# Ternary weights made on GpSimd and ScalarE during stage 3, and the first tile of stage 4 started within stage 3's end

## What was changed

- The ternary weights are made in stage 3, in 128 pieces of 128x512: GpSimd does two tensor_scalar operations on a piece (times 1/scale plus a large constant that rounds; then clamp), ScalarE takes the constant off and writes fp8, and the piece goes to a buffer in HBM. The two fp8 weight tiles are read back at the end of stage 3. `slots` puts 26 pieces beside tile 0, 36 beside tile 1, and 23, 23 and 20 beside the last three.
- The first h tile of stage 4 starts behind stage 3's last mean; the last norm, the roundings of tiles 3 and 4 and the column sums of w2 are slotted between its groups.
- In stage 3 one visit per tile takes all logarithms and exponentials; the doubling of x is folded into the output addition on VectorE, the rounding's add moves from ScalarE to GpSimd, and the buffers between ScalarE and VectorE become three. The output groups wait for each gate chunk by itself.
- In a stage 3 tile, even and odd tokens lie in two halves, so the gate's second tap works on contiguous columns.
- In stage 4 the multiplication of c by its scale goes from VectorE to GpSimd.

```diff
-    nc = bass.Bass("TRN2", target_bir_lowering=False)
+    nc = bass.Bass("TRN2", target_bir_lowering=False, dynamic_dma_scratch_size=8192)
...
+    wq8 = nc.dram_tensor("wq8", [128, 2 * DCH * DH], F8).ap()
...
-            xqb = [sb(s2, f"xqb{i}", [128, ST], BF16) for i in range(2)]
+            rg.append(sb(s2, "rg2", [128, ST], F32))
...
+            wring = [sb(s2, f"wring{i}", [128, 512], F32) for i in range(4)]
+            w8 = [sb(s2, f"w8{i}", [128, 512], F8) for i in range(2)]
...
+        def scalar_ln_second(e, t):
+            ev = LNE["2", t]
+            d = ln_rs(ev)
             e.wait_ge(S["p3rd"], 2 * t + 1)
             if t:
+                e.wait_ge(S["p3m2"], DCH * t)
                 e.wait_ge(S["p3xn"], DCH * t)
+            e.activation(d[:], vr[:], AF.Ln, bias=eps_ln[:]).then_inc(S["p3l"], 1)
+            e.wait_ge(S["p3l"], ev + 1)
+            e.activation(d[:], d[:], AF.Exp, scale=-0.5).then_inc(S["p3rs"], 1)
             e.activation(r3[:], vr[:], AF.Ln).then_inc(S["p3ra"], 1)
+            e.wait_ge(S["p3ra"], 4 * t + 1)
+            e.activation(r3[:], r3[:], AF.Exp, scale=0.5).then_inc(S["p3ra"], 1)
 
         def vector_rms_ratio(e, t):
-            e.wait_ge(S["p3ra"], 4 * t + 1)
-            e.tensor_tensor(r3[:], r3[:], ln_lsb(LNE["2", t])[:], ALU.subtract).then_inc(S["p3rd"], 1)
+            e.wait_ge(S["p3ra"], 4 * t + 2)
+            e.wait_ge(S["p3rs"], t + 1)
+            e.tensor_tensor(r3[:], r3[:], ln_rs(LNE["2", t])[:], ALU.mult).then_inc(S["p3rd"], 1)
 
...
-            e.tensor_tensor(xn[:, ch * ST:(ch + 1) * ST], Xc(ch, t * ST, (t + 1) * ST), r3[:],
+            e.tensor_tensor(halves(xn[:, ch * ST:(ch + 1) * ST]), paired(Xc(ch, t * ST, (t + 1) * ST)), paired(r3[:]),
                             ALU.mult).then_inc(S["p3xn"], 1)
 
...
+                if ch:
+                    gpsimd_x_integer(e, t, ch - 1)
+            gpsimd_x_integer(e, t, DCH - 1)
+
+        def gpsimd_x_integer(e, t, ch):
             e.wait_ge(S["x3qm"], DCH * t + ch + 1)
-            e.activation(xs, xs, AF.Copy, bias=MAGIC).then_inc(S["x3mg"], 1)
+            e.tensor_scalar(Xq(ch, t), Xc(ch, t * ST, (t + 1) * ST), MAGIC, MAGIC, ALU.add,
+                            ALU.subtract).then_inc(S["x3mg"], 1)
 
...
+        def slots():
+
+            out, i = {}, 0
+            for t in range(NT):
+                for j in range(40):
+                    if j < 32:
+                        n = int((j >= 11 and j % 3 < 2, j % 4 < 3)[t]) if t < 2 else int(
+                            j in (7, 8, 9, 10, 18, 26, 27, 28, 29, 30, 31))
+                    else:
+                        n = 2 if j >= 34 else 0
+                    n = min(n, 128 - i)
+                    out[t, j] = range(i, i + n)
+                    i += n
...
+        def wq_load(e, i):
+            if i >= 4:
+                e.wait_ge(S["p4wa"], i - 3)
+            if i < 64:
+                src = io["w1T"].rearrange("(c p) w -> p c w", p=128)[:, i % 8, (i // 8) * 512:(i // 8 + 1) * 512]
+            else:
+                src = io["w2T"].rearrange("(c p) w -> p c w", p=128)[:, (i - 64) // 2, (i % 2) * 512:(i % 2 + 1) * 512]
+            e.dma_start(wring[i % 4][:], src).then_inc(S[f"wl{i % 4}"], 16)
+
+        def wq_store(e, i):
+            e.wait_ge(S["p4wa"], i + 1)
+            e.dma_start(wq8[:, wq_at(i):wq_at(i) + 512], w8[i % 2][:]).then_inc(S[f"wo{i % 2}"], 16)
+
+        def gpsimd_wq(e, i):
+            w = wring[i % 4]
+            if i == 0:
+                e.wait_ge(S["p4ws"], 3)
+            e.wait_ge(S[f"wl{i % 4}"], 16 * (i // 4 + 1))
+            k = 4 + i // 64
+            e.tensor_scalar(w[:], w[:], wsc[:, k:k + 1], MAGIC, ALU.mult, ALU.add).then_inc(S["p4wb"], 1)
+            e.wait_ge(S["p4wb"], 2 * i + 1)
+            e.tensor_scalar(w[:], w[:], MAGIC + 1.0, MAGIC - 1.0, ALU.min, ALU.max).then_inc(S["p4wb"], 1)
+
+        def scalar_wq(e, i):
+            e.wait_ge(S["p4wb"], 2 * i + 2)
+            if i >= 2:
+                e.wait_ge(S[f"wo{i % 2}"], 16 * (i // 2))
+            e.activation(w8[i % 2][:], wring[i % 4][:], AF.Copy, bias=-MAGIC, saturate=False).then_inc(S["p4wa"], 1)
+
+        def wq_reload(e, m):
+            for k in range(2):
+                e.wait_ge(S[f"wo{k}"], 16 * 32 * (m + 1))
+            e.wait_ge(S["p3mm"], 40 * (NT - 1) + 16 * (m + 1))
+            e.dma_start((w1q, w2q)[m][:], wq8[:, m * DCH * DH:(m + 1) * DCH * DH]).then_inc(S[f"p4w{m + 1}"], 16)
+
         def p3_sync(e):
-            for t in range(3):
-                sync_x_spill(e, t)
-                if t:
-                    sync_x_out(e, t - 1)
-            sync_x_spill(e, 3)
-            e.wait_ge(S["p3mm"], 40 * NT)
-            for i in range(8):
+            for i in range(4):
                 wq_load(e, i)
-            sync_x_spill(e, 4)
-            sync_x_out(e, 2)
-            for t in (3, 4):
-                sync_x_out(e, t)
+            for t in range(NT):
+                for j in range(40):
+                    for i in PIECE[t, j]:
+                        wq_store(e, i)
+                        if i + 4 < 128:
+                            wq_load(e, i + 4)
+                    if t >= 2 and j == 39:
+                        sync_x_out(e, t - 2)
+                    if t == NT - 1 and j == 24:
+                        wq_reload(e, 0)
 
...
         def p3_gpsimd(e):
-            for t in range(3):
-                gpsimd_n3(e, t)
-                gpsimd_x_mult(e, t)
-            gpsimd_n3(e, 3)
+            for t in range(NT):
+                for j in range(40):
+                    if t and j == 36:
+                        gpsimd_n3(e, t - 1)
+                        gpsimd_x_spill(e, t - 1)
+                    if t >= 2 and j == 19:
+                        gpsimd_x_mult(e, t - 2)
+                    for i in PIECE[t, j]:
+                        gpsimd_wq(e, i)
             gpsimd_n3(e, 4)
+            gpsimd_x_spill(e, 4)
             gpsimd_x_mult(e, 3)
             gpsimd_x_mult(e, 4)
 
...
-                    if j == 32:
-                        e.wait_ge(S["p3gd"], 32 * (t + 1))
                     bank3_wait(e, G)
                     if j < 32:
                         for ch in range(DCH):
...
+                            if oc == 0:
+                                e.wait_ge(S["p3gd"], 32 * t + 17 + kc)
...
+        def scalar_excursion(e, t):
+            if t:
+                scalar_ln_third(e, t - 1, 0)
+            if t + 1 < NT:
+                scalar_ln_second(e, t + 1)
+            if t:
+                scalar_ln_third(e, t - 1, 1)
+            if t + 1 < NT:
+                scalar_rms_rest(e, t + 1)
 
...
-                e.scalar_tensor_tensor(gch[:, 1::2], vch[:, 0:ST - 1:2], pe[:, occ:occ + 1], gch[:, 1::2],
+                e.scalar_tensor_tensor(gch[:, ST // 2:ST], vch[:, 0:ST // 2], pe[:, occ:occ + 1], gch[:, ST // 2:ST],
                                        ALU.mult, ALU.add).then_inc(S["p3gd"], 1)
...
+                for oc in range(DCH):
+                    vector_oe(e, t, oc)
+                    for ch in norm[3 * oc:3 * oc + 3]:
+                        vector_ln_scale(e, t + 1, ch)
+                        if ch == 1:
                             vector_rms_ratio(e, t + 1)
+                    if oc >= 3:
+                        for ch in norm[3 * (oc - 3):3 * (oc - 3) + 3]:
+                            vector_xn(e, t + 1, ch)
+                    if t >= 2:
+                        for ch in range(2 * oc - 8, 2 * oc - 6) if norm else (oc,):
+                            if ch >= 0:
+                                vector_x_round(e, t - 2, ch)
+
+        def vector_tail(e, i):
+            if i == 0:
+                vector_x_max(e, 3)
+            if i == 2:
+                vector_ln_var(e, LNE["3", NT - 1])
+            if 2 <= i < 6:
+                vector_ln_sub(e, LNE["3", NT - 1], 2 * (i - 2))
+                vector_ln_sub(e, LNE["3", NT - 1], 2 * (i - 2) + 1)
+            if i in (4, 10):
+                vector_x_scale(e, 3 + (i - 4) // 6)
+            if i == 8:
+                vector_x_max(e, 4)
+            if i == 17:
+                vector_x_ends(e, 4)
+            for t, a in ((3, 11), (4, 18)):
+                if a <= i < a + 4:
+                    vector_x_round(e, t, 2 * (i - a))
+                    vector_x_round(e, t, 2 * (i - a) + 1)
 
...
-            for i in range(8, 64):
-                wq_load(e, i)
+            wq_reload(e, 1)
             p4_load(e, 1)
+            for t in (3, 4):
+                sync_x_out(e, t)
+            stream_done(e)
             p4_residual_load(e, 0)
-            e.wait_ge(S["p4wq"], 64)
...
-            if t == 0 and hc % 8 == 0:
-                e.wait_ge(S["p4wq"], hc + 8)
+            if t == 0 and hc == 0:
+                e.wait_ge(S["p4w1"], 16)
+                e.wait_ge(S["p3oe"], DCH * NT)
...
+                    if s == 0 and i == 9:
+                        scalar_c_scale(e, 0)
```

(108 more changed lines are left out.)

355 lines of the change are left out of this document (134 added, 221 removed), and 4 rows, old and new, of the table SEMS.

## What the kernel has to compute

```python
# layer 1, mixer (stage 3): n is the batch axis of 2, so the Toeplitz mix has two taps
xn = x / (norm(x) * 1024 ** -0.5 + 1e-8)
u = silu(xn @ Wu.T + bu)                 # 1024 -> 2048
v = silu(xn @ Wv.T + bv)
o = u * toeplitz(zero, pos, v)           # o[1] also takes pos * v[0]
x = layernorm(x + (o @ Wo.T + bo + x))

# layer 1, feed-forward (stage 4)
def act_quant(x):
    scale = 127.0 / clip(max(abs(x), axis=-1), 1e-5)
    return clip(round(x * scale), -128, 127) / scale
def weight_quant(w):
    scale = 1.0 / clip(mean(abs(w)), 1e-5)
    return clip(round(w * scale), -1, 1) / scale
h = act_quant(x) @ weight_quant(w1).T    # 1024 -> 4096
h = silu(depthwise_conv1d(h))            # 3 taps along the sequence
x = layernorm(x + act_quant(h) @ weight_quant(w2).T)
```

## Baseline

| | us |
|---|---|
| median of 3 runs | 2101.22 |
| the profiled execution, device time | 2107.72 |
| its span on the slowest core (core 5) | 2105.9 |
| spans of the 8 cores | 2075.7 to 2105.9 |
| TensorE busy in matmuls | 1530.0 (73%) |
| VectorE busy | 1216.6 (58%) |
| ScalarE busy | 1023.1 (49%) |
| GpSimd busy | 448.7 (21%) |

### Profiler output for the unedited kernel

The page is one execution under the profiler, slowest core; times in us unless marked ns, Lnnn a source line. Parts: engine busy times, 40 slices in busy tenths (PEclk is TensorE's granted clock), DMA queues, the critical chain, the costliest instruction groups (busy, mean ns, idle before and its releaser), DMA issues.

```text
span 2105.9 us, 28263 instructions; the slowest of 8 cores (2075.7 to 2105.9 us)
## 1 busy us (share of the span) xinstructions
PE 1530.0 (73%) x8772; PEld 832.8 (40%) x8772; DVE 1216.6 (58%) x1810; ACT 1023.1 (49%) x1579; POOL 448.7 (21%) x345
## 2 busy tenths in 40 slices
PE   0854465878889798988888798114555899999995
PEld 0653332434344354544444354012113454545552
DVE  0322147667687676555465663346776968686742
ACT  1002213777587565626354534227774646565641
POOL 1323512022221300000111111343430020202024
PEclk9876656889899899999989899556766999999997
DMA  9998785467756995600101010506662000111012
GB/s 240 159 175 174 151 180 122 108 162 188 250 184 186 236 233 96 120 1 1 33 1 33 17 33 17 160 32 217 190 206 61 17 1 1 33 49 42 24 40 87
DMA packets 96370, 224.32 MB, mean 107 GB/s; under 512 B 9184, under 2 KB 45536, under 8 KB 92256
## 3 DMA queue, kind: packets, MB, share of 16 engines
q1 hardware_dynamic: 73936, 159.67, 25.3%
q0 software_dynamic: 15712, 53.86, 15.5%
q10 hardware_dynamic: 6576, 9.00, 2.1%
HBM read 238.43 MB, written 29.48 MB: 127 GB/s over the span
## 4 chain that ended last, share of the span: by engine, by line
PE 38%; DVE 17%; DMA 15%; ACT 13%; issue 12%; POOL 2%; DVEq 1%; ACTq 1%; POOLq 0%; SPq 0%
PE p4pm L1800 10%; DMA sbf<-sTe_i 5%; PE psm L1485 5%; PE psm L916 4%; PE psm L894 4%; PE psm L1480 3%; DVE p4acc L1892 3%; ACT p4acc L2031 3%; ACT p4c L2038 2%; DMA wst<-w2T_i 2%; DMA mtab<-mtab_i 2%; DMA xqd<-xqb 2%; PE p4pm L1788 2%; DMA xbin<-xpre_i 2%; PE psvar L881 2%
## 5 line engine op out<-in xcount | busy, mean ns | idle before, releaser
L1788 PE MATMUL p4pm<-p4xq,p4w1q 128*128 128x416 bf16 (+1 forms) x1280 | 271.1, 369 | 122.9 <-DVE p4acc L1892 92.1
L1892 DVE SCALAR_TENSOR_TENSOR p4acc<-p4pm,cwm,p4acc 128x412 f32<-128x412 f32 (+1 forms) x320 | 186.1, 637 | 82.5 <-ACT p4acc L2031 82.4
L1788 PEld LDWEIGHTS p4pm<-p4xq,p4w1q 128*128 128x128 fp8e4 x1280 | 126.9, 104 | 265.3 <-issue 194.0
L1800 PE MATMUL p4pm<-p4ch,p4w2q 128*128 128x412 f16 (+1 forms) x1280 | 226.8, 336 | 0.0
L684 POOL TENSOR_TENSOR tst<-tst,sbf 128x512 f32<-128x512 f32 x96 | 124.1, 1312 | 423.0 <-ACT tst L675 423.0
L916 PE MATMUL psm<-VB,w2b 128*128 128x412 bf16 x960 | 185.1, 351 | 7.3 <-ACT VB L1113 3.8
L894 PE MATMUL psm<-xa,w2b 128*128 128x412 bf16 x960 | 183.0, 349 | 6.5 <-DVE Y L996 5.8
L1800 PEld LDWEIGHTS p4pm<-p4ch,p4w2q 128*128 128x128 fp8e4 x1280 | 123.9, 97 | 97.2
L675 ACT ACTIVATE tst<-qb 128x512 f32<-128x512 int32 x96 | 55.5, 621 | 186.0 <-DMA sbf<-sTe_i 166.9
L2146 POOL TENSOR_TENSOR p4x<-p4x,p4yt 128x412 f32<-128x412 f32 (+1 forms) x40 | 49.8, 1249 | 423.0 <-DVE p4yt L1955 405.2
L2031 ACT ACTIVATE p4acc<-p4pm,cb,cwm 128x412 f32<-128x412 f32 (+1 forms) x160 | 109.9, 689 | 51.4 <-PE p4pm L1788 41.2
(11 more groups left out here) (200 smaller groups left out, 2702.6 us busy)
## 6 DMA issues: line engine op xcount, KB each, us to landing
wst<-w1T_i SPq DMA_DIRECT2D x64, 512.0 KB, 7.5
wst<-w2T_i SPq DMA_DIRECT2D x64, 512.0 KB, 4.8
qb<-qTw_i SPq DMA_DIRECT2D x96, 256.0 KB, 5.9
sbf<-sTe_i SPq DMA_DIRECT2D x96, 256.0 KB, 7.1
xbin<-xpre_i POOLq DMA_DIRECT2D x16, 1024.0 KB, 23.7
xr<-xpre_i POOLq DMA_DIRECT2D x12, 1024.0 KB, 25.4
X<-xin_i SPq DMA_DIRECT2D x2, 4120.0 KB, 27.1
xspill<-X ACTq DMA_DIRECT2D x5, 1648.0 KB, 16.7
```

Source lines behind the costliest of these rows:

```text
L1788: mm = e.matmul(ps4[g % 4][:, 0:ow(t) + 4], w1q[:, ch * DH + hc * 128:ch * DH + (hc + 1) * 128], xq[t % 2][:, ch * TW:ch * TW + ow(t) + 4] ...
L1800: mm = e.matmul(ps4[g % 4][:, 0:ow(t)], w2q[:, hc * 1024 + oc * 128:hc * 1024 + (oc + 1) * 128], cqh[t % 2][:, hc * OW:hc * OW + ow(t)], s ...
L1892: e.scalar_tensor_tensor(a, ps4[g % 4][:, 2 * k:2 * k + ow(t)], cwm[:, hc * 3 + k:hc * 3 + k + 1], a, ALU.mult, ALU.add).then_inc(S[f"p4t{ ...
```

## On the chip

New time over old: 0.9498, so faster.

The changed kernel takes 1996.17 us (median of 6 runs, 1991.88 to 1999.59) against 2101.56 us for the kernel before, also timed anew (median of 6). The ratio is 0.9498, 95% interval 0.9473 to 0.9522: faster by 105 us, about half of the 201 us that were predicted, and outside the range.

The account below looks back on a forecast made before the run. Bound: the 300 us from stage 3's last output group to the second h tile, where ternary pieces are made. 2101 - 205 (this stretch) - 25 (stage 3) + 30 (stage 4) = 1901 us; predicted 1900, range 1845 to 1970.

Parts of the forecast that it names:

- The bound: Last output group of stage 3 (about 1315 us) to second h tile (about 1615 us): 205 of 300 us removed.
- The sum: Whole kernel: 2101 us, less 205 between the stages, less 25 in stage 3, plus 30 in stage 4, is 1901 us.
- Stage 3, the step that failed: Stage 3's five tiles: ScalarE and VectorE lose waits and strided work, 25 us saved if GpSimd keeps up.
- its way to a slower kernel: Stage 3: ScalarE takes pieces in order; at 4 us per GpSimd operation the kernel ends near 2400 us; chance of slower 0.03.
- 1985 us: Whole kernel if a 512-column GpSimd operation takes 1.6 us, which alone would cost about 60 us.
- Stage 4: Sixteen scale products a tile on GpSimd, about 31 us, make ScalarE and the last y tile wait: 30 us charged.

## Review

### Why the prediction was wrong

The main cause of the measured 105 us: the ternary weights no longer stand between stage 3 and stage 4. The gap between the last output group and the first h tile fell from 118.1 to 25.5 us and the first h tile from 181.5 to 101.6 us, 172.5 us together. The main cause of the shortfall: the pieces slowed stage 3, about half of it by what GpSimd did just before them. With the pieces beside its last three tiles left out (and with them w2's weights) the kernel took 1902.25 us, 94 us less; with all of them made and only GpSimd's norm multiplications and the spill of the norm's result to HBM put behind a tile's last pieces it took 1946.94 us, 49 us less.

Point by point:

- **The bound.** That the stretch between the stages was a chain of ternary pieces, and that taking them out of it would free most of 300 us, was right. The sum kept 95 us of it; 127.1 were left. Of the 32 us too few, 15.5 are at the start: 10 us were allowed until weights and activations are there, and it took 25.5, since TensorE waited 15.6 us for the last cast, behind the last pieces, and the load of the activations stood behind the last store. In those 15.6 us ScalarE waited 10.04 us for one 64 KB store, which landed with the 1648 KB spill issued before it. With norm and spill put behind the pieces the gap was 14.0 us. The other 16.6 are the first h tile: 85 us estimated, from 41 us of taps and an estimate for the rest, and 101.6 measured. VectorE was busy 72.28 us in it; TensorE waited 14.3 us there for taps and 7.2 and 5.9 us for single steps of the roundings' maxima, and w2's column sums, for which the sum had no term, held it for 10 us.
- **Stage 3, the step that failed.** The prediction took 25 us off stage 3 "if GpSimd keeps up" and judged that by busy time: 23 pieces of at most 2.6 us in a tile of 105 us. The prices were even better (0.80 and 0.65 us for the two operations, 1.46 us a piece, so 34 us in such a tile), and GpSimd was busy only 65 to 69 us in tiles of 115 to 119 us. Yet stage 3 took 48.1 us more instead of 25 less, which is 73 of the roughly 84 us by which the profiled kernel missed the sum. The question was not whether GpSimd has time in a tile, but whether it has the piece ready when ScalarE comes to it: ScalarE goes through its stream in order, so a piece that GpSimd starts 10.57 us late, behind eight norm multiplications, stops casts and silus that have nothing to do with weights. The spill behind the norm adds to it, as the stores and loads of pieces land late beside it; the run that gained 49 us moved both, so their shares are not known. The Trainium skill's page "PSUM — Partial Sum Buffer", section "Engine vs sequencer instructions", says that the queues of ScalarE, VectorE and GpSimd are strict first in, first out; the trace agrees, with ScalarE's 13.39 us in front of one piece and the cast behind it. The prediction said the same thing itself, as its way to a slower kernel ("ScalarE takes the pieces in order"), but let it depend on a price of 4 us an operation, where order was enough at 0.80 and 0.65 us. It also named 1985 us for a price of 1.6 us an operation (a sum that gives up the 25 us as well); that the measured 1996 lies near this is chance, since the operations took half of that or less.
- **Not the number of store buffers, not the new order of norms.** Four store buffers instead of two gave 1987.72 us, with TensorE's wait for the last cast unchanged at 79 us; the first store and the first load behind each spill still took 8.6 to 12.8 us in it. The regrouped norms and logarithms cost nothing: tiles 0 and 1 gained 5.0 and 2.6 us, and tiles 3 and 4, in the run without pieces beside the last three, took 85.5 and 83.2 us against 106.8 and 87.7 before. The 25 us estimated for them were too few, if pieces had cost nothing: over the five tiles the same run gained 33 us against the kernel before (432.3 against 465.4), and that with a wait of 17.9 us in tile 2.
- **Stage 4.** For the move of c's scale to GpSimd 30 us were charged; with it undone alone the kernel took 1995.17 us, so the move costs nothing. By the stretches it gains: from the first h matmul to the end the slowest core took 600.4 us with the products on GpSimd and 609.7 with them on VectorE. The products took 1.8 us each on GpSimd, as estimated (31 us for sixteen; 28.8 measured), but they fit beside TensorE's y groups: from the first y to the end 426.0 us against 431.0 in the kernel before. Stage 4 did give 7.9 us back in all, since the second h tile got longer (72.8 us from its start to the first y, against 59.9); with the products on VectorE it is 79.1, so it is not GpSimd's doing. What the trace shows, and no run tested, is that the end of tile 0's row maxima now falls into the second h tile, where before it came ahead of it: TensorE waits 7.2 us in one piece while VectorE takes them and 2.0 us for their reciprocal, and its own 20 matmuls for them take 3.4 us, 12.6 us of the 12.9. The scaling and rounding of tile 0 ran in the second h tile before the change too.

The 32 us missing in the transition and the 22 us charged too much for stage 4 (30 against 7.9) partly cancel; what failed is the stage 3 term, in its sign.

What stays open: of the 94 us, 45 remain with norm and spill behind. Moving six pieces of each of the last three tiles to earlier groups moved their waits (23.8 us at the first output group became 25.1 us at the norm's squares) and gave nothing, at 1944.07 us; but it put them beside the spill, where stores took up to 10.6 us, so it does not say what the pieces cost by themselves. A run with the spill alone moved would separate it from the norm.

### What to carry to other kernels

When work for an otherwise idle engine is fed into another engine's in-order stream, compare not busy shares but the order in both streams: at each hand-over, what does the producer do just before, and what unrelated work stands behind the consumer's wait? Here a 10 us batch and a large DMA in front of eight short pieces, four times over, cost 49 us, and putting them behind the pieces cost nothing. And a wait attributed to a store or a buffer is worth an experiment before it is mended: with twice the buffers TensorE's wait was the same. Look also at which large transfer is under way when small ones are waited for.

### What the runs showed of the hardware

- GpSimd's tensor_scalar of 512 columns, float32 in and out, took 802 ns (multiply by a scalar of each partition, add) and 654 ns (min, max). The same kind of instruction with a bf16 result took 1727 ns for 412 columns, 4.2 ns a column against 1.3 to 1.6. The comparison of 1024 columns in the kernel before, also with a bf16 result, took 3243 ns, 3.2 a column. No run changed the type alone. The Trainium skill's page "GPSIMD Engine Reference", section "Elementwise — side-by-side cycle accounting", has 769 ns for 512 elements in the best case; the 654 ns here are below it, and the measurement decides.
- A DMA of 1648 KB under way went with late small ones: stores of 64 KB took 2.2 us (median), and 12.2 us when issued 3.3 us behind the spill of 1359.90 us, with which they landed; loads of 256 KB took 3.2 us (median of tiles 2 to 4), and 12.0 behind the same spill. With four store buffers the first store behind each spill took 8.9 to 12.8 us. ScalarE's longest wait for a store was 10.0 us in the changed kernel and 3.2 us with norm and spill behind the pieces.
